# Attention of a two-layer vision tower on eight cores: scores in row tiles, one maximum per group of heads, image ends laid over the next image, slot norm moved to the experts

## The chip, the cores and the metric

The kernel runs on the 8 cores of one Trainium2 chip, each core with 8 of the 64 images. The time is the device time of the slowest core, in microseconds. An engine is named as in the profile: PE is TensorE's matmuls and PEld its weight loads, DVE is VectorE, ACT is ScalarE, POOL is GpSimd, SP is SyncE, which issues most DMAs.

## What is computed

Per image of 196 tokens (two tiles of 98) and width 192: patch embedding, a test-time-training attention, a mixture of four experts, then the two parts that the change touches, a causal attention with sinks (12 heads of 16) and a soft mixture of 64 experts with 16 slots each.

```
att = jnp.einsum('bhqd,bhkd->bhqk', q, k) * scale
att = jnp.where(causal[None, None], att, -jnp.inf)
att = jnp.concatenate([sink_col, att], axis=-1)
att = jax.nn.softmax(att, axis=-1)[..., 1:]
y = jnp.einsum('bhqk,bhkd->bhqd', att, v)
y = (y @ W_proj + b_proj) * rezero
...
logits = jnp.einsum('bmd,npd->bmnp', x, phi_n)
D = jax.nn.softmax(logits, axis=1)
C = jax.nn.softmax(logits.reshape(bsz, m, n * p), axis=-1)
Xs = jnp.einsum('bmd,bmnp->bnpd', x, D)
hdn = _layernorm(Xs, ln_g[:, None, :], ln_b[:, None, :])
hdn = jnp.einsum('bnpd,ndh->bnph', hdn, w1) + b1[:, None, :]
hdn = jax.nn.gelu(hdn, approximate=False)
Ys = jnp.einsum('bnph,nhd->bnpd', hdn, w2) + b2[:, None, :]
Y = jnp.einsum('bsd,bms->bmd', Ys, C)
```

## The kernel before

The program has three stages on each core. The first ("tm", up to about 255 us) makes tokens, the first attention and its experts. The second ("ad") runs, per image, the causal attention and the slot logits and sums. The third ("exp") runs the 64 experts in 16 steps of four over the slots of all 8 images and mixes the results back to tokens. Between the second and third there is a barrier of all engines. The order of work on each engine is written out by hand, engine by engine; the engines meet only at semaphores, and each runs its own list in order.

**Attention stage.** `body(m, n, f)` runs the attention of image m beside the dispatch (logits, softmax over tokens, slot sums) of image n = m-1, and the front of image f = m+1. The heads come in 4 groups of 3. `scores` multiplies q by k per head: q of each head stands in rows of its own of a 96-row tile `qT[:, g, j]` that is zero elsewhere, so that the whole tile of keys `kT` can be streamed against it; two more matmuls add the causal mask. `peaks` on VectorE takes the maxima per head, `weights_exp` on ScalarE the exponentials, `turn_scores` on TensorE the transposes, `weightsT_out` on ScalarE the copies back, `values` on TensorE the products with v. After group 3 come `turn_back`, `attended`, `turn_y`, `project`, `add_residual`, `d_layernorm`, `d_turn_x`: the image's end. The dispatch has 4 quarters of 256 slots: `logits`, `col_peaks`, `d_exp`, `turn_weights`, `d_weights_out` (ScalarE), `slot_sums`, and on VectorE `slot_stats` and `slot_norm`, which normalise the slots on their way to `slot_in`; POOL takes the power -0.5 (`slot_root`). SP stores the slots to memory (`slots`). The row maximum over all slots goes `tokens_max`, `turn_max`, `rows_max`, `spread_max`, `less_row_max`, `mix_exp`. `tail` is the dispatch of the last image.

**Expert stage.** Step k on TensorE is `turn(k + 1)` (transposes of x), `hidden(k)`, `output(k - 1, 0)`, `output(k - 1, 1)`; from `FIRST_MIX` on, a `mix_round` (tokens from two tiles of y, one image) stands ahead of each half of output. VectorE applies the expert's gain and shift in `take_xT`, takes the outputs with `take_y` and sums mixes with `add_mix`. ScalarE sends y through a DMA into the layout of slots (`move_y`), POOL adds the bias (L2049); only then can a mix read the tile. SP loads x, w_1 and w_2 into 4, 4 and 3 buffers.

## Time and profile before

| | us |
|---|---|
| runs shown | 815.46 and 822.82, median 819.14 |
| the profiled execution | 810.08 |
| its span, slowest core (7) | 808.3 |
| spans of the cores | 793.6 to 808.3 |
| PE busy, share of the span | 722.8 (89%) |
| DVE | 484.1 (60%) |
| ACT | 323.6 (40%) |
| POOL | 167.7 (21%) |

The profile is one execution on the slowest core; "busy" is time with at least one instruction of that engine in work. PE's ends are modelled, so its share is no measure of peak. The granted clock is a share of 2.4 GHz. The start in a row of the timeline is in us from the span's start; a row merges neighbours of one line, and its second number is the time they took together. A window's row gives its bounds, its length, the busy time and instructions of the engines asked for (all five in the order PE, PEld, DVE, ACT, POOL), the granted clock, the busy share of the DMA engines and GB/s. A row of a group gives busy us and mean ns of one, then the idle time ahead of it and what ended it.

### The profile page before, as it was taken

Reading aid. Unit: us, or ns where it says so; the run is one execution under the profiler, and the core shown is the slowest. Engines: PE = TensorE matmul, PEld = TensorE weight load, DVE = VectorE, ACT = ScalarE, POOL = GpSimd, SP = SyncE. Lnnn points to the kernel's source line nnn. Section 1 sums busy time; section 2 is a strip of 40 time slices with the busy share of each in tenths; the row PEclk is TensorE's granted clock in tenths of the full one; section 3 lists DMA queues with packets and bytes.
Section 4 is the critical chain, followed back from the end, with each engine's and each line's share of the span. In section 5 each row is a group of like instructions: output and inputs, shape, how many; then the busy total and the mean of one; then the engine's idle time right before and its main releaser. Section 6 shows DMA issues by size and latency. Waiting matters only on the chain. (4 is left out here: it accounts for less than half of the span.)

```text
span 808.3 us, 13640 instructions; the slowest of 8 cores (793.6 to 808.3 us)
## 1 busy us (share of the span) xinstructions
PE 722.8 (89%) x5160; PEld 649.2 (80%) x5160; DVE 484.1 (60%) x1628; ACT 323.6 (40%) x876; POOL 167.7 (21%) x141
## 2 busy tenths in 40 slices
PE   4489999999989899999999999976799699799896
PEld 3368788888877697988888887966799699699895
DVE  4446766667665478888989898868333233223225
ACT  1133333333315375848566665743332213113111
POOL 3354365443420011111011111011001110110112
PEclk9879899999999999999999999988798889889888
DMA  9100000000003400010000010003899798699312
GB/s 207 41 11 1 11 11 11 1 0 1 1 1 90 157 1 1 40 41 2 40 2 40 2 41 1 40 2 116 243 272 284 223 249 232 156 238 232 83 47 73
DMA packets 44859, 65.51 MB, mean 81 GB/s; under 512 B 2641, under 2 KB 35191, under 8 KB 44504
## 3 DMA queue, kind: packets, MB, share of 16 engines
q1 hardware_dynamic: 35210, 58.19, 25.1%
q10 hardware_dynamic: 9584, 6.45, 4.0%
q8 instruction: 41, 0.67, 0.3%
q14 instruction: 24, 0.20, 0.1%
HBM read 50.84 MB, written 7.50 MB: 72 GB/s over the span
## 5 line engine op out<-in xcount | busy, mean ns | idle before, releaser
L2189 ACT ACTIVATE exp_hid<-exp_psum,expw_vectors 128x128 f32<-128x128 f32 x192 | 51.6, 403 | 146.1 <-PE exp_psum L2089 146.1
L2121 PE MATMUL exp_psum<-exp_y_tile,mix_weights 128*98 128x193 f32 x256 | 53.4, 365 | 15.6 <-POOL exp_y_tile L2049 15.6
L1550 ACT ACTIVATE ad_weights<-token_psum,ad_npk 98x98 f32<-98x98 f32 x192 | 60.0, 395 | 16.8 <-DVE ad_npk L1699 16.7
L2049 POOL TENSOR_TENSOR exp_y_tile<-exp_y_tile,exp_b 128x768 f32<-128x768 f32 x14 | 23.1, 1674 | 193.3 <-DMA exp_y_tile<-exp_y 193.3
L1342 PE MATMUL token_psum<-ad_kT,ad_qT 96*98 96x196 f32 (+1 forms) x384 | 63.1, 299 | 0.0
L2121 PEld LDWEIGHTS exp_psum<-exp_y_tile,mix_weights 128*98 128x98 f32 x256 | 45.8, 184 | 18.8 <-POOL exp_y_tile L2049 16.5
L2229 DVE COPY exp_y<-exp_psum 128x384 f32<-128x384 f32 x32 | 17.9, 558 | 70.6 <-PE exp_psum L2112 70.6
L1256 POOL TENSOR_TENSOR ad_s_rstd<-ad_s_veps,ad_mhalf 128x2 f32<-128x2 f32 x32 | 22.3, 695 | 180.4 <-DVE ad_s_veps L1765 180.4
L2112 PE MATMUL exp_psum<-expw_w,exp_hid 128*128 128x192 f32 x264 | 52.7, 358 | 0.0
L1409 PE MATMUL token_psum<-ad_d_xnT,ad_phi 96*128 96x196 f32 x256 | 51.6, 348 | 0.6 <-ACT ad_d_xnT L1575 0.6
L514 PE MATMUL token_psum<-tm_m_xnT,tm_moe 97*96 97x196 f32 (+1 forms) x256 | 52.0, 355 | 0.0
L1451 PE MATMUL token_psum<-ad_d_xn,ad_d_weights 98*128 98x193 f32 x256 | 50.6, 336 | 0.0
L528 PE MATMUL token_psum<-tm_moe,tm_hidT 97*98 97x192 f32 (+1 forms) x256 | 47.5, 327 | 3.2 <-DVE tm_acc L868 2.1
L2112 PEld LDWEIGHTS exp_psum<-expw_w,exp_hid 128*128 128x128 f32 x264 | 49.6, 213 | 0.6
L1409 PEld LDWEIGHTS token_psum<-ad_d_xnT,ad_phi 96*128 96x128 f32 x256 | 44.6, 201 | 1.9 <-ACT ad_d_xnT L1575 1.9
L528 PEld LDWEIGHTS token_psum<-tm_moe,tm_hidT 97*98 97x98 f32 (+1 forms) x256 | 41.1, 165 | 6.1 <-issue 6.0
L514 PEld LDWEIGHTS token_psum<-tm_m_xnT,tm_moe 97*96 97x96 f32 (+1 forms) x256 | 44.2, 177 | 2.0
L319 POOL TENSOR_TENSOR tm_zrstd<-tm_zvar,tm_mhalf 98x24 f32<-98x24 f32 x8 | 33.3, 4163 | 57.3 <-DVE tm_zvar L737 57.3
L1451 PEld LDWEIGHTS token_psum<-ad_d_xn,ad_d_weights 98*128 98x128 f32 x256 | 42.0, 192 | 1.8 <-issue 1.0
L1342 PEld LDWEIGHTS token_psum<-ad_kT,ad_qT 96*98 96x98 f32 x384 | 41.5, 166 | 1.7 <-ACT ad_weightsT L1559 0.2
L429 PE MATMUL token_psum<-tm_w_in,tm_xnT 96*98 96x384 f32 (+3 forms) x128 | 38.0, 445 | 2.1 <-DVEq L936 2.1
L2246 DVE TENSOR_TENSOR exp_acc<-exp_acc,exp_psum 98x386 f32<-98x386 f32 x16 | 8.9, 557 | 49.9 <-PE exp_psum L2121 49.9
(252 smaller groups left out, 1600.0 us busy)
## 6 DMA issues: line engine op xcount, KB each, us to landing
expw_w<-in_soft_w SPq DMA_DIRECT2D x19, 1152.0 KB, 13.7
exp_w<-in_soft_w SPq DMA_DIRECT2D x13, 1152.0 KB, 14.2
exp_y_tile<-exp_y ACTq DMA_DIRECT2D x64, 96.0 KB, 8.6
slots<-ad_slot_in SPq DMA_DIRECT2D x7, 768.0 KB, 3.3
expw_x<-slots SPq DMA_DIRECT2D x8, 384.0 KB, 12.2
exp_x<-slots SPq DMA_DIRECT2D x8, 384.0 KB, 11.4
tm_xp<-in_patches SPq DMA_DIRECT2D x8, 196.0 KB, 2.6
out<-exp_acc SPq DMA_DIRECT2D x8, 147.0 KB
```

The costliest lines, as they stand in the source:

```text
L319: nc.gpsimd.tensor_tensor(out[:], x[:], mhalf[:, 0:x.shape[1]], ALU.pow).then_inc(done, 1)
L429: mm = nc.tensor.matmul(o, xnT[f.b][0:K, c, t * TP:(t + 1) * TP], w_in[0:K, c, lo:hi], start=c == 0, stop=c == 1)
L514: mm = nc.tensor.matmul(HB[e % 2][0:DP, o * TOKENS:(o + 1) * TOKENS], w_1[0:K, c, e, o * DP:(o + 1) * DP], m_xnT[0:K, c], start=c == 0, st ...
L528: mm = nc.tensor.matmul(YB[0:TP, t * D:(t + 1) * D], hidT[e % 2][0:K, c, t * TP:(t + 1) * TP], w_2[0:K, c, e], start=c == 0, stop=c == 1)
L1342: nc.tensor.matmul(o, qT[:, g, j, t * TP:(t + 1) * TP], kT[:, g, 0:(t + 1) * TP], start=t == 0, stop=True, skip_group_check=True)
L1409: mm = nc.tensor.matmul(ps[0:128, cols_bank(n, q), s * TOKENS:(s + 1) * TOKENS], phi[:, c, (2 * q + s) * 128:(2 * q + s + 1) * 128], d_xnT ...
L1451: mm = nc.tensor.matmul(ps[0:128, sums_bank(n, q), s * (D + 1):(s + 1) * (D + 1)], d_weights[q % 2][:, t, s * 128:(s + 1) * 128], d_xn[n % ...
L1550: ins = nc.scalar.activation(weights[:, j, columns], ps[0:TP, j, columns], ACT.Exp, bias=npk[:, t, h:h + 1])
L2049: nc.gpsimd.tensor_tensor(slots, slots, b_2[:, tile].unsqueeze(1).to_broadcast([128, IMAGES // 2, D]), ALU.add).then_inc(y_ready, 1)
L2112: mm = nc.tensor.matmul(ps[0:ROWS, bank, parity * D:(parity + 1) * D], hid[k % 2][:, m, e], w_2[k % W2_BUFS][:, e, m], start=m == 0, stop= ...
L2121: mm = nc.tensor.matmul(ps[0:TP, bank, t * (D + 1):(t + 1) * (D + 1)], mix_weights[:, n, tile, tokens], y_tile[tile % Y_BUFS][:, n], start ...
L2189: ins = nc.scalar.activation(hid[k % 2][:, m, e], ps[0:128, HIDS + e, m * ROWS:(m + 1) * ROWS], ACT.Gelu, bias=b_1[:, k * GE + e, m:m + 1])
```

## The change

- **Row tiles.** `qT` and `kT` become one tile `qkT` without zero padding. The scores of a group are twelve passes of 32 rows, three heads in three row groups of the array and three banks; the mask matmuls follow for all three. One signal a group.
- **One maximum per group.** One reduction over 3 heads x 3 blocks of 98 columns, then a small one that also brings in the sinks.
- **Token maximum** from the kept logits by `tensor_tensor` maxima instead of strided reductions of PSUM.
- **Overlapped ends.** `body(m)` now holds the attention of image m, the end of image m-1's attention, the first two quarters of its dispatch and part of the others, the last slot sums of image m-2, and the projections of image m+1. v has two buffers. The banks are dealt anew.
- **Engines.** `d_weights_out` goes from ScalarE to VectorE. All three copies of transposed weights of a group stay on ScalarE, the third with a semaphore of its own.
- **Slot norm with the experts.** VectorE only copies sums and denominator to `slot_in`; `read_x` and `normalise_x` compute statistics and norm of x in the expert stage, POOL the power (`root_x`). TensorE's `turn` waits for `x_ready` instead of the load.
- **FIRST_MIX** goes from place 1 of step 5 to place 0 of step 6.

The core of the diff:

```diff
-    kT = sb("kT", [GH * SLOT, GROUPS, TOKENS])
-    qT = sb("qT", [GH * SLOT, GROUPS, GH, TOKENS])
-    v1 = sb("v1", [TP, TT, HEADS, SLOT])
+    qkT = sb("qkT", [GH * SLOT, GROUPS, 2 * TOKENS])
+    qT, kT = qkT[:, :, 0:TOKENS], qkT[:, :, TOKENS:2 * TOKENS]
...
+            else:
+                pe.wait_ge(pT_done, 2 * (n * GROUPS + g))
+                pe.wait_ge(pT_last, n * GROUPS + g)
+            for t, columns in ((0, slice(0, TP)), (1, slice(TP, CAUSAL))):
+                for j in range(GH):
+                    rows = slice(SLOT * j, SLOT * (j + 1))
+                    nc.tensor.matmul(ps[0:TP, j, columns], qT[rows, g, t * TP:(t + 1) * TP], kT[rows, g, 0:(t + 1) * TP],
+                                     start=t == 0, stop=True, skip_group_check=True)
             for j in range(GH):
-                h = g * GH + j
-                if h >= GH:
-                    pe.wait_ge(pT_done, n * HEADS + (h - GH + 1))
-
-                for t, o in ((0, ps[0:TP, j, 0:TP]), (1, ps[0:TP, j, TP:CAUSAL])):
-                    nc.tensor.matmul(o, qT[:, g, j, t * TP:(t + 1) * TP], kT[:, g, 0:(t + 1) * TP],
-                                     start=t == 0, stop=True, skip_group_check=True)
                 for m in (ps[0:TP, j, 0:TP], ps[0:TP, j, TOKENS:CAUSAL]):
                     mm = nc.tensor.matmul(m, ident_b[0:TP, 0:TP], mask_qk[:], start=False, stop=True, skip_group_check=True)
-                mm.then_inc(scores_psum, 1)
+            mm.then_inc(scores_psum, 1)
...
+        def body(m, bank_free=None):
+
+            R, P, F, G = m >= 2, m >= 1, m + 1 < IMAGES, m + 2 < IMAGES
+            if P: turn_qk(m)
+            if P: turn_back(m - 1)
+            if R: spread_max(m - 2)
+            if P: scores(m, 0)
+            if R: slot_sums(m - 2, 2)
+            if P: turn_y(m - 1)
+            if F: project_v(m + 1)
+            if P: project(m - 1)
             turn_scores(m, 0)
+            if bank_free is not None: bank_free()
+            if F: project_qk(m + 1, 1)
             scores(m, 1)
+            values(m, 0)
+            if F: project_qk(m + 1, 0)
+            if R: slot_sums(m - 2, 3)
+            if P: d_turn_x(m - 1)
             turn_scores(m, 1)
+            if P: logits(m - 1, 0)
             scores(m, 2)
+            values(m, 1)
+            if P: logits(m - 1, 1)
+            if P: turn_weights(m - 1, 0)
+            if P: logits(m - 1, 2)
+            if P: slot_sums(m - 1, 0)
             turn_scores(m, 2)
             scores(m, 3)
+            if P: logits(m - 1, 3)
+            if P: turn_weights(m - 1, 1)
+            if P: slot_sums(m - 1, 1)
+            values(m, 2)
             turn_scores(m, 3)
+            if P: turn_weights(m - 1, 2)
             values(m, 3)
+            if P: turn_weights(m - 1, 3)
+            if P: turn_max(m - 1)
+            if G: turn_x(m + 2)
...
+        def body(m):
+
+            R, P, F = m >= 2, m >= 1, m + 1 < IMAGES
+            if F: xnT_out(m + 1)
+            if P: qkT_out(m)
+            if P: yT_out(m - 1)
             weights_exp(m, 0)
             weightsT_out(m, 0)
+            if F: v_out(m + 1)
+            if R: mix_exp(m - 2)
             weights_exp(m, 1)
             weightsT_out(m, 1)
+            if P: d_xnT_out(m - 1)
+            if P: d_exp(m - 1, 0)
             weights_exp(m, 2)
             weightsT_out(m, 2)
+            y_raw_out(m, 0)
+            if P: d_exp(m - 1, 1)
+            if P: d_exp(m - 1, 2)
             weights_exp(m, 3)
             weightsT_out(m, 3)
+            if P: d_exp(m - 1, 3)
...
+            group = slice(g * GH, (g + 1) * GH)
+            dve.wait_ge(scores_psum, n * GROUPS + g + 1)
+            nc.vector.tensor_reduce(peak[:, group, 2:2 + CAUSAL // TP], ps[0:TP, 0:GH, 0:CAUSAL].rearrange("p h (b k) -> p h b k", k=TP),
+                                    AX_X, ALU.max, negate=True).then_inc(peaks_read, 1)
+            dve.wait_ge(peaks_read, n * GROUPS + g + 1)
+            nc.vector.tensor_reduce(npk[:, group], peak[:, group].rearrange("p h (t b) -> p h t b", t=TT), AX_X,
+                                    ALU.min).then_inc(npk_done, 1)
...
+        def d_weights_out(n, q):
+
+            dve.wait_ge(rows_psum, n * 4 + (q + 1))
+            if q >= 2:
+                dve.wait_ge(slots_psum, n * 4 + (q - 1))
+            nc.vector.tensor_copy(d_weights[q % 2][:].rearrange("p t s -> p (t s)"), ps[0:TP, rows_bank(n, q), 0:TT * QW]).then_inc(d_weights_done, 1)
+
+        def slot_out(n, q):
 
             dve.wait_ge(slots_psum, n * 4 + (q + 1))
-            raw = ps[0:128, sums_bank(n, q), 0:2 * (D + 1)].rearrange("p (s d) -> p s d", s=2)
-            for s in range(2):
-                nc.vector.bn_stats(s_stats[q % 2][:, s], raw[:, s, 0:D])
-            own.done(nc.vector.tensor_copy(s_den[q % 2][:], raw[:, :, D]))
-            own.settle()
-            own.done(nc.vector.tensor_tensor(s_den[q % 2][:], s_den[q % 2][:], s_den[q % 2][:], ALU.mult))
-            for s in range(2):
-                ins = nc.vector.bn_aggr(s_mv[q % 2][:, s], s_stats[q % 2][:, s])
-            own.done(ins)
-            own.settle()
-            nc.vector.scalar_tensor_tensor(s_veps[q % 2][:], s_den[q % 2][:], LN_EPS, s_mv[q % 2][:, :, 1], ALU.mult, ALU.add).then_inc(s_veps_done, 1)
-
-        def slot_norm(n, q):
-
-            dve.wait_ge(s_rstd_done, n * 4 + (q + 1))
-            if q == 0:
-                dve.wait_ge(stored, n * 16 + 16)
-            for s in range(2):
-                ins = nc.vector.tensor_scalar(slot_in[:, 2 * q + s], ps[0:128, sums_bank(n, q), s * (D + 1):s * (D + 1) + D],
-                                              s_mv[q % 2][:, s, 0:1], s_rstd[q % 2][:, s:s + 1], ALU.subtract, ALU.mult)
-            ins.then_inc(slots_done, 1)
+            if q == 0 and n > 0:
+                dve.wait_ge(stored, n * 16)
+            nc.vector.tensor_copy(slot_in[:, 2 * q:2 * q + 2].rearrange("p s d -> p (s d)"),
+                                  ps[0:128, sums_bank(n, q), 0:2 * (D + 1)]).then_inc(slots_done, 1)
...
-        FIRST_MIX = 5
+        FIRST_MIX = 6
         USES = 2 * STEPS_E + len(MIXES)
 
         def mixes_at(k, place):
 
-            at = 2 * (k - FIRST_MIX) + place - 1
+            at = 2 * (k - FIRST_MIX) + place
...
-                pe.wait_ge(x_in[k % W1_BUFS], (k // W1_BUFS + 1) * 16)
+                pe.wait_ge(x_ready, k + 1)
...
+            def read_x(k):
+
+                rows = x[k % W1_BUFS]
+                dve.wait_ge(x_in[k % W1_BUFS], (k // W1_BUFS + 1) * 16)
+                for e in range(GE):
+                    nc.vector.bn_stats(x_stats[k % 2][:, e], rows[:, e, 0:D])
+                nc.vector.tensor_tensor(x_veps[k % 2][:], rows[:, :, D], rows[:, :, D], ALU.mult).then_inc(stats_steps, 1)
+                dve.wait_ge(stats_steps, 2 * k + 1)
+                for e in range(GE):
+                    ins = nc.vector.bn_aggr(x_mv[k % 2][:, e], x_stats[k % 2][:, e])
+                ins.then_inc(stats_steps, 1)
+                dve.wait_ge(stats_steps, 2 * k + 2)
+                nc.vector.scalar_tensor_tensor(x_veps[k % 2][:], x_veps[k % 2][:], LN_EPS, x_mv[k % 2][:, :, 1], ALU.mult, ALU.add).then_inc(x_veps_done, 1)
+
+            def normalise_x(k):
+
+                rows = x[k % W1_BUFS]
+                dve.wait_ge(x_rstd_done, k + 2)
+                for e in range(GE):
+                    ins = nc.vector.tensor_scalar(rows[:, e, 0:D], rows[:, e, 0:D], x_mv[k % 2][:, e, 0:1], x_rstd[k % 2][:, e:e + 1],
+                                                  ALU.subtract, ALU.mult)
+                ins.then_inc(x_ready, 1)
...
+            read_x(1)
+            normalise_x(0)
+            normalise_x(1)
             take_xT(0)
             for b in range(Y_BUFS):
                 nc.vector.memset(y_tile[b][:, :, D:], 1.0)
             for k in range(STEPS_E):
                 if k + 1 < STEPS_E:
                     take_xT(k + 1)
+                if k + 2 < STEPS_E:
+                    read_x(k + 2)
                 for at in mixes_at(k, 0):
                     add_mix(at)
                 if k > 0:
                     add_mix(at)
                 if k > 0:
                     take_y(k - 1, 1)
+                if k + 2 < STEPS_E:
+                    normalise_x(k + 2)
```

What stands in a row on TensorE in the middle of an image of the attention stage (L1342 and L1345 are scores and masks, L1409 logits, L1354 the transposes of weights, L1451 slot sums, L1423 the transposes of column weights). Before:

```order
L1409 MATMUL token_psum<-ad_d_xnT,ad_phi 128x196 x4
L1342 MATMUL token_psum<-ad_kT,ad_qT 98x98
L1342 MATMUL token_psum<-ad_kT,ad_qT 98x196
L1345 MATMUL token_psum<-ad_mask_qk,ad_ident_b 98x98 x2
L1342 MATMUL token_psum<-ad_kT,ad_qT 98x98
L1342 MATMUL token_psum<-ad_kT,ad_qT 98x196
L1345 MATMUL token_psum<-ad_mask_qk,ad_ident_b 98x98 x2
L1342 MATMUL token_psum<-ad_kT,ad_qT 98x98
L1342 MATMUL token_psum<-ad_kT,ad_qT 98x196
L1345 MATMUL token_psum<-ad_mask_qk,ad_ident_b 98x98 x2
L1451 MATMUL token_psum<-ad_d_xn,ad_d_weights 128x193 x4
L1354 MATMUL token_psum<-ident,ad_weights 98x98 x9
```

And after, from the transposes of group 2 to the slot sums of quarter 1 (L1359 weights, L1346 scores, L1350 masks, L1436 logits, L1450 column weights, L1477 slot sums):

```order
L1359 MATMUL token_psum<-ident,ad_weights 98x98 x9
L1346 MATMUL token_psum<-ad_qkT 98x98 x3
L1346 MATMUL token_psum<-ad_qkT 98x196 x3
L1350 MATMUL token_psum<-ad_mask_qk,ad_ident_b 98x98 x6
L1436 MATMUL token_psum<-ad_d_xnT,ad_phi 128x196 x4
L1450 MATMUL token_psum<-ident,ad_col_weights 98x128 x4
L1477 MATMUL token_psum<-ad_d_xn,ad_d_weights 128x193 x4
```

The scores of three heads now stand together with their masks behind them, directly behind the transposes of the group before; the slot sums of a quarter stand directly behind its transposes.

On ScalarE the same place, after (L1587 and L1589 are copies of transposed weights, L1596 the copy of raw y, L1614 and L1617 `d_exp`, L1578 the exponentials of scores):

```order
L1587 COPY ad_weightsT<-token_psum 98x294 x2
L1589 COPY ad_weightsT<-token_psum 98x294
L1596 COPY ad_y_raw<-token_psum 96x392
L1614 COPY mix_weights<-token_psum 128x392
L1617 ACTIVATE ad_col_weights<-token_psum,ad_col_peak 128x196 x2
```

Before, the copy of d_weights (L1599) and one `d_exp` stood between the copies of a group and the next exponentials, and no copy of y stood there until group 3:

```order
L1559 COPY ad_weightsT<-token_psum 98x294 x3
L1599 COPY ad_d_weights<-token_psum 98x512
L1579 COPY mix_weights<-token_psum 128x392
L1590 ACTIVATE ad_col_weights<-token_psum,ad_col_peak 128x196 x2
L1550 ACTIVATE ad_weights<-token_psum,ad_npk 98x98
```

On VectorE in the expert stage, one step of mixes, before (L2207 and L2211 `take_xT`, L2244 `add_mix`, L2229 `take_y`):

```order
L2207 TENSOR_SCALAR exp_xT_a<-exp_psum,expw_vectors 128x128 x4
L2211 TENSOR_SCALAR exp_xT_b<-exp_psum,expw_vectors 128x128 x2
L2244 COPY exp_acc<-exp_psum 98x386
L2229 COPY exp_y<-exp_psum 128x384
L2244 COPY exp_acc<-exp_psum 98x386
L2229 COPY exp_y<-exp_psum 128x384
```

After (L2264 and L2268 `take_xT`, L2239 to L2246 `read_x`, L2301 `add_mix`, L2286 `take_y`, L2253 `normalise_x`):

```order
L2264 TENSOR_SCALAR exp_xT_a<-exp_psum,expw_vectors 128x128 x4
L2268 TENSOR_SCALAR exp_xT_b<-exp_psum,expw_vectors 128x128 x2
L2239 BN_STATS exp_x_stats<-expw_x 128x6 x4
L2240 TENSOR_TENSOR exp_x_veps<-expw_x 128x4
L2243 BN_AGGR exp_x_mv<-exp_x_stats 128x2 x4
L2246 SCALAR_TENSOR_TENSOR exp_x_veps<-exp_x_veps,exp_x_mv 128x4
L2301 COPY exp_acc<-exp_psum 98x386
L2286 COPY exp_y<-exp_psum 128x384
L2301 COPY exp_acc<-exp_psum 98x386
L2286 COPY exp_y<-exp_psum 128x384
L2253 TENSOR_SCALAR expw_x<-expw_x,exp_x_mv,exp_x_rstd 128x192 x4
```

The statistics stand behind `take_xT`, the scaling of x behind the last `take_y` of the step.

## Rows read from the trace of the kernel before

**Rows 1.** Windows of core 7, a middle image of the attention stage

```profile
360.00:397.50 37.50, 36.77 (x305) 31.84 (x304) 33.11 (x121) 24.11 (x67) 4.17 (x6) 1.00 0.06 23
```

**Rows 2.** Windows of TensorE in the expert stage, first core 0, then core 7

```profile
573.00:785.20 212.20, 197.53 (x1500) 0.92 0.79 212
...
573.00:785.20 212.20, 195.84 (x1434) 0.87 0.79 210
...
651.20:665.30 14.10, 14.10 (x97) 0.81 0.98 272
```

**Rows 3.** Groups of instructions, shapes kept apart

```profile
L1696 DVE TENSOR_REDUCE ad_peak<-token_psum 98x1 f32<-98x98 f32 x96 | 24.6, 256 | 10.3 <-PE token_psum L1345 9.7
...
L1745 DVE TENSOR_REDUCE ad_col_peak<-token_psum 128x2 f32<-128x392 f32 x32 | 17.8, 556 | 0.0
...
L1757 DVE BATCH_NORM_STATS2 ad_s_stats<-token_psum 128x6 f32<-128x192 f32 x64 | 19.9, 354 | 4.1 <-PE token_psum L1451 3.7
...
L1773 DVE TENSOR_SCALAR ad_slot_in<-token_psum,ad_s_mv,ad_s_rstd 128x192 f32<-128x192 f32 x64 | 27.6, 472 | 11.4 <-POOL ad_s_rstd L1256 11.3
...
L1599 ACT COPY ad_d_weights<-token_psum 98x512 f32<-98x512 f32 x32 | 18.8, 587 | 6.5 <-PE token_psum L1423 5.7
...
L1813 DVE TENSOR_TENSOR mix_weights<-mix_weights,token_psum 128x1568 f32<-128x1568 f32 x8 | 14.3, 1787 | 7.6 <-PE token_psum L1438 7.6
...
L82 DVE TENSOR_SCALAR ad_xn<-h,ad_mv,ad_rstd 98x192 f32<-98x192 f32 x16 | 5.3, 376 | 0.0
```

**Rows 4.** TensorE's timeline in that image: scores, values, and the image's end

```profile
366.50 0.67 PE L1342 MATMUL token_psum<-ad_kT,ad_qT 96*98 96x98 f32 x4
367.01 0.26 PE L1345 MATMUL token_psum<-ad_mask_qk,ad_ident_b 98*98 98x98 bf16 x2
367.10 0.71 PE L1342 MATMUL token_psum<-ad_kT,ad_qT 96*98 96x98 f32 x4
...
370.62 0.55 PE L1366 MATMUL token_psum<-ad_weightsT,ad_v 98*32 98x196 f32 x6
370.98 0.36 PE L1367 MATMUL token_psum<-ad_weightsT,ad_v 98*32 98x98 f32 x6
371.27 0.75 PE L1342 MATMUL token_psum<-ad_kT,ad_qT 96*98 96x98 f32 x4
...
386.06 0.54 PE L91 MATMUL token_psum<-ident,ad_y 98*96 98x98 f32 x4 [0.37 <-DVE ad_y L1728]
```

**Rows 5.** ScalarE's timeline in that image: d_exp, exponentials, copies of transposed weights

```profile
367.18 0.49 ACT L1579 COPY mix_weights<-token_psum 128x392 f32<-128x392 f32 x1
367.56 0.76 ACT L1590 ACTIVATE ad_col_weights<-token_psum,ad_col_peak 128x196 f32<-128x196 f32 x2
368.19 1.81 ACT L1550 ACTIVATE ad_weights<-token_psum,ad_npk 98x98 f32<-98x98 f32 x6
370.23 1.02 ACT L1559 COPY ad_weightsT<-token_psum 98x294 f32<-98x294 f32 x3 [0.23 <-PE token_psum L1354]
```

**Rows 6.** TensorE's timeline at the ends of the attention stage

```profile
281.47 2.73 PE L1328 MATMUL token_psum<-ident,ad_qk 98*96 98x98 f32 x16
...
541.02 0.89 PE L91 MATMUL token_psum<-ident,ad_d_xn 98*96 98x98 f32 x4 [2.64 <-DVE ad_d_xn L82]
...
567.04 1.08 PE L2063 MATMUL exp_psum<-ident,expw_x 128*128 128x128 f32 x4 [5.87 <-PEq L984]
```

**Rows 7.** Waits (total, times, longest) and timeline, expert stage

```profile
PE exp_psum L2121 <- POOL exp_y_tile L2049: 15.6, 3, 6.5
...
619.59 0.70 PE L2063 MATMUL exp_psum<-ident,exp_x 128*128 128x128 f32 x4
619.80 0.56 DVE L2229 COPY exp_y<-exp_psum 128x384 f32<-128x384 f32 x1 [1.80 <-PE exp_psum L2112]
...
625.04 2.22 PE L2112 MATMUL exp_psum<-expw_w,exp_hid 128*128 128x192 f32 x12
633.74 2.89 PE L2121 MATMUL exp_psum<-exp_y_tile,mix_weights 128*98 128x193 f32 x8 [6.48 <-POOL exp_y_tile L2049]
```

561 lines of the change are left out of this document (274 added, 287 removed).

## The prediction

> **What bounds the kernel now.** I read the windows by stage first, then TensorE's timeline inside one image, then the waits of the expert stage. In a middle image of the attention stage (37.5 us each) TensorE is busy 36.77 us, VectorE 33.11 and ScalarE 24.11, at granted clock 1.00 [rows 1]: TensorE bounds it, VectorE is close. Start to start, TensorE's rows of that image sum to about 35.7 us; the other 1.8 are gaps around its end, where the transposes of y wait for `attended` [rows 4] and those of d_xn for the norm. At both ends the stage is thin: image 1's q/k transposes start at 281.5, image 7's d_xn is transposed at 541.0, and the experts start at 567.0, after a barrier [rows 6]. In the expert stage TensorE is busy 195.8 of 212.2 us at a clock of 0.87 on core 7, the slowest, and 0.92 on core 0 [rows 2]; three waits for the biased y tiles take 15.6 us [rows 7]. So three things count: TensorE's work per image, the waits a new order makes, and the expert stage's gaps and clock.
>
> **Scores in row tiles.** Before, each head contracts over all 96 rows: four passes and two mask passes, and the next head starts 0.60 us on (0.64 behind the later ones), 1.9 us a group of three [rows 4]. The streaming part of a head is 0.49 us (the masks begin 0.51 us after it). After, three heads sit in three row groups. No row of before shows row tiles; the nearest are the value products, which use column tiles: twelve passes of the same 196 and 98 columns start at 370.62 and the next work at 371.27, 0.65 us where one after another they would take 3 x 0.49 = 1.47 [rows 4]. I take 0.65, plus 0.3 for six masks, plus 0.1 for changing the shape of the array twice more: 1.05 us a group, 0.85 less. Bounds: 0.9, and 2.0 if the tiles run one after another, which is worse than before.
> The nearest row shows 0.65 us for three tiles. The Trainium skill (TensorE: Matmul & The Clock Gate, Measured speedup vs the span model) gives 3.07 for four row tiles and 2.38 for three column tiles; 1.47/2.38 would make the products 0.62 us and the group 1.02. The same skill (TensorEngine Tiling (Array Packing), Key Properties) says that changing the tiling mode drains TensorE, which speaks against masks at full height behind each group; the 0.1 above is a guess at that from the value rows' tail.
> TensorE's own work becomes 35.7 - 4 x 0.85 = 32.3 us an image.
>
> **VectorE and ScalarE.** A VectorE reduction costs 0.256 us for 98 elements and 0.556 for 392, so about 1.02 ns an element [rows 3]; the one maximum over 882 is 1.07 us, with its small follower 1.24 a group, where three heads took 1.94: -2.8 us an image. Slot statistics and norm leave (per quarter 2 x 0.275 for the sums, 0.7 for the small ones, 0.86 for the norm, 2.1 us) and a copy of 0.56 comes: -6.2. The copies of d_weights come from ScalarE, 4 x 0.68: +2.7 (they cost ScalarE 0.587 each, -2.3 there). The q copies fall from 2.2 to 1.0, the token maximum from 3.5 to 2.0. VectorE: 33.1 - 2.8 - 6.2 + 2.7 - 1.2 - 1.5 = 24.1; ScalarE 24.1 - 2.3 - 1.0 = 20.8. Neither can bound an image; their order can.
>
> **The waits the new order makes.** I laid out one middle image: TensorE in its new order with the start-to-start times of its old rows, VectorE and ScalarE behind it. Durations: exponentials of a group 1.81 us, three copies of transposed weights 1.02, d_exp 1.1 with its copy [rows 5]; 0.2 from a last pass to its reader. TensorE then waits: 1.0 at logits(0), since the copy of d_xnT stands behind group 1's copies on ScalarE; 0.5 at scores(3) for the copies of group 2; 0.5 at logits(3) for d_exp(1), which stands on ScalarE behind those copies; 0.9 at slot_sums(1), whose weights VectorE copies only after logits(3)'s peak; 0.2 at values(3), 0.5 at turn_weights(3), 0.3 at the next turn_qk, which waits for the last d_weights, and 0.1 for the q/k copies. Sum 4.0: 36.3 us against 37.5. ScalarE's in-order queue is what eats the saving: it sits idle between group 2's exponentials and TensorE's transposes while d_exp(1) is ready behind. Bounds: 32.3 if all are hidden, 38.0 if each is half as long again.
>
> **The two ends of the attention stage.** Image 0's attention runs alone until 281.5 now, with its tail (y back, projection, d_xn) at the end. After, that tail moves into image 1. A bare group is 1.05 + 0.1 + 1.24 + 1.9 (exponentials with the last transposes) + 0.7 = 5.0 us against 4.7; three groups from 257 (3 us later than now for image 1's projections) and the last values give 273.4, 8 us earlier. Image 1 has no older slot sums: 34.2. Images 2 to 5: 4 x 36.3. Image 6: 36.0. Image 7 projects nothing: 33.5. That ends at 522.3. Then image 7's own tail: transposes back, 1.2 for attended, two older slot sums that wait for slot_out(2) behind the 1.79 us subtraction [rows 3], projection, norm: d_xn is transposed 11 us on, at 533.3, against 541.0. From there to the barrier now 26.0 us [rows 6]; the last quarter's chain loses statistics, power and norm (2.9 us for a copy of 0.56): 23.6. The experts' block starts at 556.9, **10.1 earlier**. Body bounds: +11 and -28 on it.
>
> **The slot norm with the experts.** At entry nothing covers it: two read_x at 4 x 0.28 for the sums and 0.9 for the rest, POOL's power 0.7 in parallel, normalise_x at 3 x 0.29 + 0.38 = 1.25 us (128x192 sums and 98x192 scaling in [rows 3]), twice before the first copy of xT. The first products start **5.5 us** later; x for steps 2 and 3 lands before VectorE gets there.
> In the steady steps the 3.3 us fit beside VectorE's work, but not their place: VectorE does take_y(k-1, 1), then normalise_x(k+2), and TensorE's next instruction behind output(k-1, 1) is turn(k+2), which waits for it. Now TensorE runs on at 619.59 while VectorE begins the y copy at 619.80 [rows 7]; so the gap is 0.21 + 0.48 + 1.25 + 0.05 = **2.0 us in each of 13 steps, +26**. Bounds: 1.5 if the y copy is waited for in part, 2.6 if the scaling runs at the 0.47 us that reads of PSUM take [rows 3]. The statistics themselves stand ahead of add_mix and wait for an x that was asked for a step before; a landing of 12 us reaches VectorE in time, one over 17 would not.
>
> **The mixes half a step later.** The three waits of 15.6 us end when the y tiles are biased [rows 7]; at 625.04 only one half output stands between the hidden products and the mix. From place 1 of step 5 to place 0 of step 6 another half output, a turn and a hidden stand ahead, about 8.5 us at the rows' pace, over the 6.5 waited: **-15.6**. One mix moves from the steps to the end, which changes the place and not the sum.
>
> **The clock of the expert stage.** Work at full clock is 195.8 x 0.87 = 170.4 us on core 7. Dense steps with mixes go at 0.81 [rows 2]; after each long gap it is 1.00 for a while. With 2 us idle in every 14 the load falls by a seventh. I take 0.92, what core 0 was granted for the same work [rows 2]: 170.4/0.92 + 26 = 211.2 against 212.2, **-1.0** for gaps, stalls and clock together. Bounds: clock 1.00, 196.4 (-15.8); 0.81, 236.4 (+24.2).
>
> **Sum.** On the profiled execution (810.1 us, of which 808.3 span): -10.1 + 5.5 - 1.0 = -5.6, 804.5. The median shown is 1.011 times that execution: **813.5 us**. About 2% (16 us) is what a measurement of this kernel can tell from no change.
>
> **Rivals.**
> 1. The waits in the images are hidden better than my layout says. For it: before, the same engines leave TensorE 1.8 us of waits an image with VectorE at 88%, and VectorE now has 9 us to spare. Against: the four waits that come from ScalarE's order. At 32.8 us an image the seven bodies save 24 more: 780 on the profile's scale, 789.
> 2. Slower: in the expert stage the clock stays low and the 26 us are paid in full. For it: the dense row at 0.81. Against: core 0's 0.92 and the 1.00 after gaps. It decides from a mean clock under 0.86; at 0.81 the stage is 25.2 us longer than forecast: 829.7, 839. The same page of the Trainium skill (TensorE: Matmul & The Clock Gate, the note on the peak-current limiter) says that dense matmuls on three cores of a die hold the die at 13/16 while the load lasts; by it the whole stage would run at 0.81 and this rival would be the result. The rows agree with the level and not with its lasting.
> 3. The row tiles don't overlap: 2.0 us a group, 3.8 more an image, about 27 in all: 831, 841. The column tiles speak against it.
> 4. The gaps let the clock go to 1.00: -14.8 more, 790, 798.5.
>
> **Chances.** Forecast 0.48; rival 1 0.2; rival 2 0.12; rival 3 0.1; rival 4 0.1. Faster by over 2% (below 803): rival 1, most of 4, a little of the forecast's spread, 0.30. Slower (over 835.5): rivals 2 and 3 less their mild forms, 0.18. Within: 0.52. The range takes in rival 1 and rival 2: 787 to 840; the forecast's own is 802 to 826.
>
> **What the profile after would show.** Twelve score passes and six masks inside about 1.05 us. An image period near 36.3, with gaps at logits(0), scores(3), slot_sums(1). The experts' block near 557 and its first hidden products 11 us later. No wait for y tiles; instead TensorE's turn waiting about 2 us a step for x that VectorE scales. A clock near 0.92 there. I am wrong if VectorE's place in line or ScalarE's does not matter, if the tiles run in turn, or if the clock follows something else than TensorE's idle time.

## The result: slower by 3%

| | before | forecast | after |
|---|---|---|---|
| median of the timed runs, us | 812.4 (10 runs) | 813.5 | 837.1 (11 runs) |
| ratio to before | | 1.00 | 1.031, 95% interval 1.028 to 1.035 |
| profiled execution, of it span | 810.1, 808.3 | 804.5, 802.7 | 835.4, 833.6 |
| q/k transposes of image 1 start | 281.5 | 273.4 | 276.4 |
| image 7's d_xn transposed | 541.0 | 533.3 | 546.7 |
| experts' block starts | 567.0 | 556.9 | 571.6 |
| first hidden products | 573.0 | 568.4 | 582.3 |
| last half output done | 785.2 | 779.6 | 807.8 |

In some executions, also of kernels with hardly a wait in the expert stage, two or more neighbouring cores are granted a lower clock than the rest; medians here are of all runs, ratios and intervals of the runs without that, and where only one was left no ratio is given.

The time lies in the forecast's range, but the forecast was "no change", and the kernel is slower by more than 2%. Of the 30.9 us between forecast and span, 14.7 arise in the attention stage, 14.3 in the expert steps, the rest at the entry and the end.

The windows of core 5, the slowest after, answer to [rows 1, 2]: a middle image, image 1, and the expert steps. Columns: stretch, length, busy time of PE, PEld, DVE, ACT and POOL, granted clock, DMA share, GB/s.

```profile
354.38:391.13 36.75, 33.14 (x302) 27.66 (x303) 25.16 (x61) 20.04 (x59) 1.39 (x2) 1.00 0.06 22
276.43:317.62 41.19, 37.35 (x284) 30.21 (x283) 22.16 (x55) 18.96 (x58) 1.39 (x2) 0.83 0.00 1
582.27:807.81 225.54, 192.45 (x1425) 183.99 (x1425) 104.32 (x337) 52.88 (x193) 37.30 (x28) 0.91 0.73 190
```

A middle image is 0.5 us shorter than before (37.23 from transposes to transposes, where the prediction took 37.5), and TensorE is idle for 3.6 us of it, where the window of before had 0.7. Image 1 takes 4.4 us more than its neighbours, at a mean clock of 0.83. The steps take 225.5 us for the 212.2 of before.

These are the slowest cores, and before, the cores lay far apart. There the steps took 200.9 to 203.2 us on cores 0 to 3 and 206.9 to 212.0 on cores 4 to 7; the forecast was worked out on core 7, the longest, with the clock of core 0. After they took 218.5 to 225.9. The steps of core 0 before (length, TensorE's busy time, granted clock, DMA share, GB/s):

```profile
573.20:774.40 201.20, 186.53 (x1434) 0.92 0.82 221
```

Core by core the stage has become 7 to 25 us longer, 13.3 between the two slowest.

TensorE's timeline at a group of scores answers to [rows 4]: twelve 32-row passes, six masks, then the next work.

```profile
393.78 0.76 PE L1346 MATMUL token_psum<-ad_qkT 32*98 32x98 f32 x12
394.47 0.47 PE L1350 MATMUL token_psum<-ad_mask_qk,ad_ident_b 98*98 98x98 bf16 x6
394.78 0.40 PE L1477 MATMUL token_psum<-ad_d_xn,ad_d_weights 98*128 98x193 f32 x1
```

From 393.78 to 394.78 is 1.00 us, against 1.9 before. TensorE's waits in the same image (total, times, longest):

```profile
PE token_psum L1436 <- ACT ad_d_xnT L1607: 1.0, 1, 1.0
PE token_psum L1477 <- DVE ad_d_weights L1775: 0.8, 1, 0.8
PE token_psum L1346 <- ACT ad_weightsT L1589: 0.7, 1, 0.7
PE token_psum L1332 <- DVE ad_d_weights L1775: 0.3, 1, 0.3
PE token_psum L1376 <- ACT ad_weightsT L1589: 0.3, 1, 0.3
PE token_psum L1450 <- ACT ad_col_weights L1617: 0.2, 1, 0.2
```

The first is logits(0), the second slot_sums(1), the third one scores, and so on: 3.3 us, mostly as laid out. The timeline at the end of the stage answers to [rows 6]; the block now begins with VectorE's statistics of x:

```profile
546.74 0.89 PE L91 MATMUL token_psum<-ident,ad_d_xn 98*96 98x98 f32 x4 [3.27 <-DVE ad_d_xn L82]
...
571.62 1.14 DVE L2239 BATCH_NORM_STATS2 exp_x_stats<-expw_x 128x6 f32<-128x192 f32 x4 [3.95 <-PEq L980]
...
576.38 1.11 PE L2097 MATMUL exp_psum<-ident,expw_x 128*128 128x128 f32 x4 [10.54 <-DVE expw_x L2253]
```

In the expert stage TensorE's waits, which answer to [rows 7], are of one kind. No wait for a y tile is left, and 33.1 us stand in 14 places ahead of `turn`, for `normalise_x`:

```profile
PE exp_psum L2097 <- DVE exp_x L2253: 19.1, 8, 4.8
PE exp_psum L2097 <- DVE expw_x L2253: 14.0, 6, 3.6
```

Nine of them are the 2.05 us that VectorE's place in line makes, one at the entry is shorter, four are longer. The longest, in the timeline (TensorE behind it, VectorE, GpSimd):

```profile
653.01 4.00 DVE L2253 TENSOR_SCALAR exp_x<-exp_x,exp_x_mv,exp_x_rstd 128x192 f32<-128x192 f32 x4
653.28 3.32 POOL L2083 TENSOR_TENSOR exp_y_tile<-exp_y_tile,exp_b 128x768 f32<-128x768 f32 x2 [5.79 <-DMA exp_y_tile<-exp_y]
657.06 1.11 PE L2097 MATMUL exp_psum<-ident,exp_x 128*128 128x128 f32 x4 [4.80 <-DVE exp_x L2253]
657.97 0.42 PE L2100 MATMUL exp_psum<-ident,exp_x 128*128 128x128 f32 x1
```

VectorE's four scalings take 4.00 us instead of the usual 1.25 while GpSimd adds the bias to a y tile; and behind the wait TensorE runs at half clock (a transpose in 0.42 us; 0.27 at full clock).

### The profile page after: what moved, and what is told of

Same layout as the page of the kernel before. It is cut to its first block and busy times, and to the rows that moved or that the text cites. A ratio compares the mean times of both kernels' runs of the same rounds, so it can differ in the third digit from the quotient of the medians.

```text
span 833.6 us, 13485 instructions; the slowest of 8 cores (824.8 to 833.6 us)
## 1 busy us (share of the span) xinstructions
PE 704.2 (84%) x5160; PEld 617.0 (74%) x5160; DVE 473.8 (57%) x1382; ACT 293.3 (35%) x820; POOL 160.2 (19%) x127
## 5 line engine op out<-in xcount | busy, mean ns | idle before, releaser
L1578 ACT ACTIVATE ad_weights<-token_psum,ad_npk 98x98 f32<-98x98 f32 x192 | 56.3, 392 | 29.8 <-DVE ad_npk L1713 29.8
L1436 PE MATMUL token_psum<-ad_d_xnT,ad_phi 96*128 96x196 f32 x256 | 55.0, 365 | 8.5 <-ACT ad_d_xnT L1607 7.5
L1436 PEld LDWEIGHTS token_psum<-ad_d_xnT,ad_phi 96*128 96x128 f32 x256 | 46.7, 209 | 12.3 <-ACT ad_d_xnT L1607 9.2
L1477 PE MATMUL token_psum<-ad_d_xn,ad_d_weights 98*128 98x193 f32 x256 | 48.7, 332 | 7.0 <-DVE ad_d_weights L1775 6.1
L2286 DVE COPY exp_y<-exp_psum 128x384 f32<-128x384 f32 x32 | 17.9, 558 | 57.8 <-PE exp_psum L2146 57.8
L1477 PEld LDWEIGHTS token_psum<-ad_d_xn,ad_d_weights 98*128 98x128 f32 x256 | 41.9, 190 | 11.0 <-DVE ad_d_weights L1775 8.1
L2155 PE MATMUL exp_psum<-exp_y_tile,mix_weights 128*98 128x193 f32 x256 | 48.8, 343 | 0.7 <-DVE exp_acc L2303 0.7
L2146 PE MATMUL exp_psum<-expw_w,exp_hid 128*128 128x192 f32 x264 | 46.6, 330 | 0.0
L1257 POOL TENSOR_TENSOR ad_d_rstd<-ad_d_veps,ad_mhalf 98x2 f32<-98x2 f32 x8 | 5.6, 696 | 200.3 <-DVE ad_d_veps L76 200.3
L2146 PEld LDWEIGHTS exp_psum<-expw_w,exp_hid 128*128 128x128 f32 x264 | 43.6, 191 | 0.5
L2069 POOL TENSOR_TENSOR exp_x_rstd<-exp_x_veps,exp_mhalf 128x4 f32<-128x4 f32 x16 | 16.3, 1017 | 142.1 <-DVE exp_x_veps L2246 142.1
L1710 DVE TENSOR_REDUCE ad_peak<-token_psum 98x9 f32<-98x882 f32 x32 | 34.4, 1077 | 11.5 <-PE token_psum L1350 11.4
L1587 ACT COPY ad_weightsT<-token_psum 98x294 f32<-98x294 f32 x64 | 23.0, 413 | 46.1 <-PE token_psum L1359 45.9
L1756 DVE TENSOR_REDUCE ad_col_peak<-token_psum 128x2 f32<-128x392 f32 x32 | 18.1, 566 | 36.7 <-PE token_psum L1436 36.7
## 6 DMA issues: line engine op xcount, KB each, us to landing
exp_w<-in_soft_w SPq DMA_DIRECT2D x13, 1152.0 KB, 13.3
```

What stands on the lines that cost most here:

```text
L1436: mm = nc.tensor.matmul(ps[0:128, cols_bank(n, q), s * TOKENS:(s + 1) * TOKENS], phi[:, c, (2 * q + s) * 128:(2 * q + s + 1) * 128], d_xnT ...
L1477: mm = nc.tensor.matmul(ps[0:128, sums_bank(n, q), s * (D + 1):(s + 1) * (D + 1)], d_weights[q % 2][:, t, s * 128:(s + 1) * 128], d_xn[n % ...
L1578: ins = nc.scalar.activation(weights[:, j, columns], ps[0:TP, j, columns], ACT.Exp, bias=npk[:, h, t:t + 1])
L1710: nc.vector.tensor_reduce(peak[:, group, 2:2 + CAUSAL // TP], ps[0:TP, 0:GH, 0:CAUSAL].rearrange("p h (b k) -> p h b k", k=TP), AX_X, ALU. ...
L2146: mm = nc.tensor.matmul(ps[0:ROWS, bank, parity * D:(parity + 1) * D], hid[k % 2][:, m, e], w_2[k % W2_BUFS][:, e, m], start=m == 0, stop= ...
L2155: mm = nc.tensor.matmul(ps[0:TP, bank, t * (D + 1):(t + 1) * (D + 1)], mix_weights[:, n, tile, tokens], y_tile[tile % Y_BUFS][:, n], start ...
```

## The experiments

Each ratio is to the kernel before, run beside it on the same chip. The medians of the kernel before range from 798 to 816 us over the chips used here, so kernels of different batches are compared by their profiles' stretches. Medians of all runs, ratios as said above:

| kernel | us | before beside it | ratio, 95% interval |
|---|---|---|---|
| norm_early | 798.5 | 815.7 | 0.988, 0.976 to 1.000 |
| no_norm | 804.8 | 815.7 | 0.971, 0.956 to 0.986 |
| before_mix_later | 776.2 | 815.7 | 0.962, 0.953 to 0.970 |
| act_order | 827.2 | 815.7 | 1.017, 1.001 to 1.032 |
| gap_filled | 836.9 | 798.4 | 1.048, 1.046 to 1.050 |
| filler | 832.8 | 798.4 | 1.042, 1.040 to 1.045 |
| heads_in_turn | 978.3 | 798.4 | none given |
| combo | 787.1 | 798.4 | 0.980, 0.976 to 0.985 |
| after_again | 865.4 | 800.1 | none given |
| gap_half | 827.1 | 800.1 | 1.033, 1.031 to 1.036 |
| no_bias | 827.0 | 800.1 | 1.035, 1.030 to 1.040 |
| combo_x_early | 780.1 | 800.1 | 0.974, 0.970 to 0.977 |
| att_norm | 807.1 | 798.3 | 1.010, 1.009 to 1.012 |
| combo_dve_copy | 832.1 | 798.3 | 1.041, 1.036 to 1.045 |
| before_mix_x | 776.3 | 798.3 | 0.971, 0.969 to 0.974 |

after_again is the changed kernel itself:

> The changed kernel unchanged, beside the next three on the same chip, since the time of the kernel before differed between the chips of the earlier runs (798 to 816 us). If the change costs the same everywhere, its ratio is 1.028 to 1.035; if what it costs is clock, and that differs by chip, the ratio is another, up to the 1.045 that the kernel with filled gaps had.

The one execution of it that would count for a ratio took 831.3 us, 1.04 of the 800.1 beside it. The two comparisons, 1.031 and 1.04, say that the cost of the change depends on the chip, as the kernel before varies more (798 to 816) than the changed one (831 and 837).

### VectorE's place in line

norm_early moves one call:

```diff
                 if k + 2 < STEPS_E:
                     read_x(k + 2)
+                    normalise_x(k + 2)
...
-                if k + 2 < STEPS_E:
-                    normalise_x(k + 2)
```

> The changed kernel, with VectorE scaling the x of step k+2 right behind its statistics instead of behind the second y copy of step k-1. In the trace of the changed kernel TensorE waits 33.1 us in 14 places of the expert stage for this scaling. Theory 1 (it is only VectorE's place in line): the waits go, nothing else moves, 837 - 31 = about 806 us. Theory 2 (the clock gives part of it back): the 192 us of work of the stage, done at a mean granted clock of 0.91 between gaps, fall to about the 0.87 that the kernel before had there without them, +9 us: about 815. Theory 3 (the scaling now delays the copies of the mixes and of y behind it): under 10 us gained, 827 or more.

Windows of its expert steps, and of the one stretch that was slow (length, TensorE's busy time, granted clock, DMA share, GB/s):

```profile
588.25:770.70 182.45, 175.28 (x1426) 0.98 0.87 235
...
655.00:662.00 7.00, 6.53 (x25) 0.57 0.92 322
```

The steps take 182.5 us for 225.5, 43 less, where the waits were only 33.1. Theory 2 is refuted the other way round: with the waits gone the clock rises, to 1.00 in nearly every stretch of ten microseconds. The longest wait left is one of 4.38 us, where VectorE stood before a late x and took the mix late:

```profile
650.66 1.14 DVE L2239 BATCH_NORM_STATS2 exp_x_stats<-expw_x 128x6 f32<-128x192 f32 x4 [5.17 <-DMA expw_x<-slots]
...
655.47 2.86 PE L2155 MATMUL exp_psum<-exp_y_tile,mix_weights 128*98 128x193 f32 x8 [4.38 <-DVE exp_acc L2301]
```

no_norm leaves out statistics, root and scaling, and so computes something else; it only bounds what they cost:

```diff
-                pe.wait_ge(x_ready, k + 1)
+                pe.wait_ge(x_in[k % W1_BUFS], (k // W1_BUFS + 1) * 16)
```

> The changed kernel without the slots' norm: the experts take the slots as they are (statistics, root and scaling of x are left out). It bounds what the norm costs in its new place, the entry of the stage with it: the 33.1 us of waits and some 5 us before the first products, 837 - 37 = 800 us if the clock stays at 0.91 in the stage, 809 if it falls to 0.87. If it comes out within 3 us of the kernel with the scaling moved forward, the entry costs nothing; I expect 5 us between them.

Its steps take 176.9 us at 0.99, 5.6 less than norm_early's, and from d_xn to the first products it takes 31.4 us where norm_early takes 36.2: the entry costs 4.8. Its timed runs scattered (783 to 819 us), and the intervals of the two overlap.

### The later mixes alone

before_mix_later is the kernel before with one edit (and the two counts that follow from it):

```diff
-        FIRST_MIX = 5
+        FIRST_MIX = 6
...
-            at = 2 * (k - FIRST_MIX) + place - 1
+            at = 2 * (k - FIRST_MIX) + place
```

> The kernel before with one edit: the mixes start half a step later, as in the changed kernel. Its three waits for y tiles were 15.6 us. Theory 1 (waits add up): they go whole, 812 - 15.6 = 797 us. Theory 2 (the clock gives it back: dense steps without those gaps are granted 0.81 to 0.87): between 803 and 812. Theory 3: a tile comes still later than half a step, and waits of 2 to 4 us stay at each of the three places: 802, with those waits in the trace.

All three theories miss: it gains 3.8%, 31 us, on this chip. On core 7 the steps are 35.6 us shorter, 34 without the mix that moved to the end (1.4 us), more than twice the 15.6 of waits. Core 7 of before is the extreme case: on cores 0 to 3 the steps go from 200.9 to 203.2 us down to 172.9 to 174.4, which is 25 to 29 without the mix, for 13.0 to 14.4 of waits. And before_mix_x, which has the same edit, ran beside a kernel before of 798.3 us and gains 22.0. Windows of its expert steps and of one step on core 7, against 0.87 and 0.81 in [rows 2]:

```profile
574.68:751.28 176.60, 173.90 (x1426) 0.99 0.92 252
651.00:665.00 14.00, 14.00 (x111) 1.00 1.08 311
```

The same dense products on all eight cores, without a gap in the second window, are granted 1.00. So density by itself does not make the 0.81 of [rows 2]. The Trainium skill (TensorE: Matmul & The Clock Gate, the note on the peak-current limiter) says that dense matmuls on three cores of a die (four of the chip's eight cores) take the whole die to this level and hold it there while the load lasts; this trace disagrees, with 1.00 for 170 us.

Nor do a core's own gaps make the 0.81. In the kernel before, core 7 has it from 606.4 to 621.0, where TensorE had had no gap since one of 0.72 us at 580 and the first long wait was still ahead:

```profile
606.40:621.00 14.60, 14.60 (x103) 0.81 1.09 265
```

In every trace that has this level here, neighbouring cores (0 and 1, 2 and 3, and so on) have it together, to some tenths of a microsecond. In after_again cores 2 and 3 were granted 0.81 for some 140 us of the expert stage, while core 0, with the same gaps in its order, had none. Cores 2 and 0 in the same window:

```profile
690.00:705.00 15.00, 14.39 (x96) 0.81 0.80 211
690.00:705.00 15.00, 12.95 (x118) 1.00 0.64 175
```

What answers to a core's own waits is 0.50. The steps of before had 0.81 for 45 us on cores 0 to 3 and for 72 to 94 on cores 4 to 7, those of before_mix_later on none. So waits on some core may still help to call it; what does stays open.

This prices the clock. The steps' work at 1.00 is 176.6 less 2.7 of waits, 173.9. After, 225.5 less 33.1 of waits is 192.4: **18.5 us are clock**. Up to 4.9 of them are 0.81, which core 5 had for 26.3 us; on cores 2 and 3, which had none in their steps, the work took 187.6 and 187.3, so the 0.50 behind the waits alone costs 13 to 14 us. Before (with one mix more, 1.4) the clock cost 212.2 - 16.3 - 175.3 = 20.6 on core 7 and 186.5 - 175.3 = 11.2 on core 0.

### Filling the gap

gap_filled and gap_half put spare products ahead of `turn`'s wait, eleven and five:

```diff
+                if k > 1:
+                    for _ in range(5):
+                        nc.tensor.matmul(ps[0:128, XT_B, 256:448], ident[:], ...)
                 pe.wait_ge(x_ready, k + 1)
```

> The changed kernel with eleven spare products of 192 columns (about 0.165 us each, 1.8 us) ahead of each of TensorE's transposes of x from step 2 on, so that most of the 2.05 us wait for VectorE's scaling is spent at work. The waits as such stay. Theory 1 (an idle TensorE is what lets its clock fall in the stage): the steps behind a 2.05 us wait run at 1.00, only the three or four longer waits still cost clock; the 192 us of work at 0.91 become about 180, 837 - 12 = 825 us. Theory 2 (dense work is what lowers the clock, as I had taken it in the prediction): the stage becomes denser and its clock falls to 0.87 or less, +8 us or more: 845. If the clock has to do with neither, 837.

> The kernel with filled gaps once more with five spare products instead of eleven: they took 0.34 us each and not 0.165, so eleven were 3.74 us and overran the 2.05 us wait by 1.7; five are 1.7 us and fit in it. Theory 1 (idleness lets the clock fall; a wait that is filled costs its own length and nothing else): the stage runs at 1.00 but for the places where VectorE's scaling takes longer than 1.25 us; the waits stay, the 18 us that the lower clock cost the changed kernel go: 0.978 of the changed kernel. Theory 2 (only the overrun kept it at 1.00): the clock stays near 0.91 and the time that of the changed kernel.

A spare product took 0.34 us, so the eleven overran; even so, with 1.7 us more in each of 14 steps the stage took 224.7 us against 225.5, at 0.99. With five, window and waits:

```profile
585.56:799.50 213.94, 200.45 (x1566) 0.98 0.77 202
```

```profile
PE exp_psum L2100 <- DVE expw_x L2256: 7.8, 6, 2.8
PE exp_psum L2100 <- DVE exp_x L2256: 5.7, 7, 1.8
```

Fill (14 x 1.79) and waits are 38.6 us, 5.5 more than the waits of the changed kernel since five scalings fell together with GpSimd's additions (2.22 to 3.65 us for 1.25); the rest, 175.3, is work at nearly full clock. Theory 1 holds for the clock: only the place of the spare products was filled, and 0.91 became 0.98. The stage is 11.6 us shorter instead of 18.

### GpSimd over VectorE

no_bias lets GpSimd add one column instead of the bias, and so leaves out part of the computation:

```diff
-                    slots = y_tile[tile % Y_BUFS][:, n:n + IMAGES // 2, 0:D]
+                    slots = y_tile[tile % Y_BUFS][:, n, 0:1]
```

> The changed kernel without GpSimd's addition of the second bias to the y tiles (one column of one slot in its place, so that the order of events stays): it leaves out part of the computation. In the changed kernel's trace VectorE's scaling of x takes 4.00, 2.75, 1.99 and 1.40 us instead of 1.25 exactly where GpSimd's 3.31 us addition lies over it. Theory 1 (the two engines hinder each other, and those four waits are where the clock falls furthest): every scaling takes 1.25 us, TensorE's waits fall from 33.1 to about 28, the clock rises to 0.94 or more, 10 us less than the changed kernel. Theory 2 (late x is what makes these waits long): they stay above 3 us.

VectorE's scalings grouped, of the changed kernel:

```profile
L2253 DVE TENSOR_SCALAR exp_x<-exp_x,exp_x_mv,exp_x_rstd 128x192 f32<-128x192 f32 x32 | 13.5, 485 | 2.2 <-POOL exp_x_rstd L2069 1.1 <-DVE exp_y L2286 0.5
```

and of no_bias:

```profile
L2252 DVE TENSOR_SCALAR exp_x<-exp_x,exp_x_mv,exp_x_rstd 128x192 f32<-128x192 f32 x32 | 10.0, 376 | 2.2 <-POOL exp_x_rstd L2069 1.1 <-DVE exp_y L2285 0.3
```

Mean 376 ns for 485; every set of four takes 1.25 us and no wait is over 2.05. The waits are 27.9 us, the steps 211.0 at 0.96, 14.5 shorter than on core 5 of the changed kernel: 5 us of waits and 9 of clock, of which up to 4.9 are the 0.81 of that core. Beside the six cores of after_again without it, on the same chip (215.8 to 222.1 us), it is about 8, of which 4.6 are waits. Late x is not what made the waits long. The Trainium skill (SBUF — State Buffer, SBUF: two separate sides) says that VectorE and GpSimd share a port pair and that an instruction that needs it holds it to its end while the other engine is blocked. The trace agrees: of the four scalings in 4.00 us the second and third took 1.77 and 1.73, and each ended 0.12 us behind one of GpSimd's two additions.

### ScalarE's order

```diff
             weights_exp(m, 1)
+            if P: d_xnT_out(m - 1)
             weightsT_out(m, 1)
-            if P: d_xnT_out(m - 1)
             if P: d_exp(m - 1, 0)
             weights_exp(m, 2)
+            if P: d_exp(m - 1, 1)
             weightsT_out(m, 2)
             y_raw_out(m, 0)
-            if P: d_exp(m - 1, 1)
```

> The changed kernel with two moves in ScalarE's order of an image: the copy of d_xnT ahead of the copies of group 1's transposed weights, and the second exponential of the slot logits ahead of the copies of group 2's. Theory 1 (ScalarE's order makes the waits): the 1.0 us at logits(0) goes, and turn_weights(1) and slot_sums(1) come earlier; an image takes 35.0 to 35.6 us instead of 36.75, 837 - 7 x 1.4 = 827 us. Theory 2 (a copy that is put first delays the copies behind it, and TensorE waits at scores(2) or scores(3) for these instead): the period stays within 0.3 us of 36.75, 835 to 839 us.

Windows of image 1 and of a middle image:

```profile
278.56:316.01 37.45, 34.74 (x285) 0.87 0.00 1
351.21:386.41 35.20, 32.75 (x302) 1.00 0.06 23
```

The wait at logits(0) goes, 1.55 us an image, and image 1 falls from 41.2 to 37.5 here and to 35.2 to 35.4 on five of the eight cores. Its fall to 0.50, from 293.7 to 303.9 in the changed kernel, is gone on all eight; what three cores still lose is a longer fall of image 0. Theory 1 holds.

filler adds three spare products at each of three places:

```diff
+            if m == 1: fill(3)
             if P: logits(m - 1, 0)
...
+            if m == 0: fill(3)
             turn_scores(m, 2)
...
+            if m == 0: fill(3)
             turn_scores(m, 3)
```

> The changed kernel with three spare products of 196 columns (about 1 us) in TensorE's order at three places: in image 0's attention ahead of the transposes of groups 2 and 3, and in image 1 ahead of logits(0), where it waits 0.9 us for the copy of d_xnT. Theory 1 (the waits at the stage's thin start let the clock fall to 0.50, at 267 and again at 293 us): both stretches at half clock go, image 0 ends 3 us earlier and image 1 takes 37 us instead of 41.2, 837 - 7 = 830 us. Theory 2 (the fall has another source): the spare products change nothing or cost 1 to 3 us, image 1 stays above 40 us.

On the profiled core (4) image 1 takes 38.7 us and image 0 stays at 34.3: the clock falls 5 us later, at 271 instead of 266. On cores 5 and 6 it falls in neither. Images 0 and 1 of core 5:

```profile
243.40:275.60 32.20, 28.82 (x259) 1.00 0.51 154
275.60:310.60 35.00, 31.70 (x292) 1.00 0.01 1
```

That is 32.2 and 35.0 us for 34.3 and 41.2, the spare products included; in the changed kernel all eight cores fall in both images. So filled waits can take the fall away in both, and Theory 1 holds, though not on every core. The total hardly gains: image 7 then took 39.1 us for 34.3 on the profiled core, and six of the eight cores have a fall there that the changed kernel has not; no run shows why.

### The row tiles

heads_in_turn issues the same passes head by head:

```diff
-            for t, columns in ((0, slice(0, TP)), (1, slice(TP, CAUSAL))):
-                for j in range(GH):
+            for j in range(GH):
+                for t, columns in ((0, slice(0, TP)), (1, slice(TP, CAUSAL))):
                     nc.tensor.matmul(ps[0:TP, j, columns], ...)
-            for j in range(GH):
                 for m in (ps[0:TP, j, 0:TP], ps[0:TP, j, TOKENS:CAUSAL]):
```

> The changed kernel with the passes of a group of scores head by head, each head's masks, which take the whole height, behind its own two passes; the row tiles then can't run side by side. The group takes 1.00 us in the changed kernel. Theory 1 (the three heads in row groups run side by side, and that is the saving): 1.9 to 2.0 us a group as in the kernel before, 3.7 us more an image of which all lies on TensorE's path: a period of 40.4 us, 837 + 27 = 864. Theory 2 (the saving comes from the one semaphore and the shorter contraction, not from the overlap): under 1.4 us a group, a period of 38 or less, 846.

A group on core 2, the least slowed, and what follows it; TensorE is not idle from 399 to 415:

```profile
404.46 0.74 PE L1346 MATMUL token_psum<-ad_qkT 32*98 32x98 f32 x4
405.13 0.29 PE L1349 MATMUL token_psum<-ad_mask_qk,ad_ident_b 98*98 98x98 bf16 x2
405.35 0.74 PE L1346 MATMUL token_psum<-ad_qkT 32*98 32x98 f32 x4
...
407.14 0.69 PE L1375 MATMUL token_psum<-ad_weightsT,ad_v 98*32 98x196 f32 x6
407.57 0.59 PE L1376 MATMUL token_psum<-ad_weightsT,ad_v 98*32 98x98 f32 x6
408.09 2.88 PE L1298 MATMUL token_psum<-ad_w_in,ad_xnT 97*98 97x384 f32 x4
```

The group takes 2.68 us, not 1.00 and not 1.9. An image without a fall of the clock takes 44.3, most take 51 or more, and so the kernel's time says more of the clock than of the passes. From 407.6 on the products run at half clock (four projections in 2.9 us, 1.5 elsewhere), though the profile shows no gap of TensorE. So idleness isn't the whole of it: passes of 32 rows, one after another, also come before a fall. That they cause it is not shown. Side by side they save 1.7 us a group against in turn, and 0.9 against full height.

### Corrected orders together

combo is act_order with this order in VectorE's steps:

```diff
                 for at in mixes_at(k, 0):
                     add_mix(at)
+                if k + 2 < STEPS_E:
+                    read_x(k + 2)
+                    if k < FIRST_MIX:
+                        normalise_x(k + 2)
                 if k > 0:
                     take_y(k - 1, 0)
                 for at in mixes_at(k, 1):
                     add_mix(at)
+                if FIRST_MIX <= k < STEPS_E - 2:
+                    normalise_x(k + 2)
                 if k > 0:
                     take_y(k - 1, 1)
```

> The changed kernel with ScalarE's two moves in the images and, in the expert stage, the statistics of x behind the first mix and its scaling ahead of the second y copy (ahead of the first one in the steps without mixes). Theory 1 (the two corrections add up, and with the waits gone the stage runs at clock 1.00): images at 35.2 us, first products at 573, 197 us from there on with no wait of 4 us at a mix: about 770 on the profile, 772 us, the fastest so far if the entry of the stage keeps its 5 us. Theory 2 (x lands too late for its scaling even there, since it is asked for behind a weight load): one or two waits of 2 to 5 us with half clock behind them: 780 or more.

combo_x_early also changes SP's queue:

```diff
-                    sp.wait_ge(xT_psum, k - W1_BUFS + 1)
-                    load_x(k)
+                if k + 1 < STEPS_E:
+                    sp.wait_ge(xT_psum, k + 1 - W1_BUFS + 1)
+                    load_x(k + 1)
```

> The kernel with both orders corrected, and with the x of step k+1 asked for ahead of the weights of step k on the sync queue instead of behind the second of them. In that kernel's trace two waits of 2.4 and 2.3 us are left behind late x, each with about 1.5 us of half clock behind it. Theory 1 (x stood behind weight loads in the queue): both waits go, 7 to 8 us less than that kernel, about 0.97 of the kernel before. Theory 2 (the stage's first steps are bound by the bandwidth, and an earlier x makes the weights later instead): the wait moves to the hidden products or the output products, same time within 3 us.

Its windows, a middle image and the expert steps:

```profile
352.86:388.06 35.20, 32.75 (x303) 1.00 0.06 23
574.57:751.90 177.33, 173.07 (x1426) 0.99 0.88 241
```

combo kept waits of 2.44 and 2.25 us. An earlier x removes the first. The second, now 2.80, is a scaling of 4.18 us, and so GpSimd's addition again. Against the changed kernel, 48 us of the steps are back.

combo_dve_copy adds to it the third copy of a group on VectorE, ahead of the next maximum:

```diff
+            last_turned(m, 0)
             peaks(m, 1)
```

> The kernel with all corrections and early x, and with the third copy of each group's transposed weights on VectorE instead of ScalarE (0.42 us each, 1.7 an image). In its images TensorE still waits 0.75 us at one scores and 0.3 at one values for ScalarE's last copy. Theory 1 (two engines share the copies, so the last one is ready 0.4 us sooner): these waits go, the period falls from 35.2 to about 34.2, 7 us in all: 0.965 of the kernel before. Theory 2 (VectorE's queue is not at hand when the last head is transposed): they are replaced by waits for VectorE, period 35 to 37, same time or slower.

```profile
PE token_psum L1346 <- DVE ad_weightsT L1709: 4.2, 3, 2.2
```

```profile
387.53 0.66 DVE L82 TENSOR_SCALAR ad_d_xn<-h,ad_d_mv,ad_d_rstd 98x192 f32<-98x192 f32 x2
388.10 0.46 DVE L1709 COPY ad_weightsT<-token_psum 98x294 f32<-98x294 f32 x1
390.64 1.08 DVE L1715 TENSOR_REDUCE ad_peak<-token_psum 98x9 f32<-98x882 f32 x1 [2.08 <-PE token_psum L1350]
```

The copy stands in VectorE's queue behind the rotation and the norm, and the scores behind it wait: 41.7 us an image at 0.92. Theory 2, and beyond its range. That all copies stay on ScalarE is right in this order of VectorE.

att_norm is act_order with early x and the slots' norm back in the attention stage, where statistics and scaling work on the copy in SBUF:

```diff
             if F: rotate_sums(m + 1)
+            if R: slot_norm(m - 2, 2)
             if R: slot_out(m - 2, 3)
+            if R: slot_stats(m - 2, 3)
```

> The restructured attention with ScalarE's order corrected, and the slots' norm back in the attention stage: VectorE takes the statistics of each quarter from its copy in SBUF and scales it there, about 2.1 us a quarter, 8.4 an image, on top of the 25.0 us that it is busy in an image of 35.2. The experts take x as it comes, asked for early. Theory 1 (VectorE has the room and the norm hides): period within 0.5 us of 35.2, no extra 5 us at the entry of the experts and no late scaling there: 768 to 772 us, the fastest. Theory 2 (33.4 us of 35.2 is too full: its copies for TensorE come late): a period of 37 to 38, and the last image's chain 3 us longer: 785 us, slower than with the norm at the experts.

Its middle image, window and TensorE's longest wait:

```profile
357.67:395.51 37.84, 33.32 (x302) 27.60 (x303) 31.22 (x93) 20.13 (x59) 4.32 (x6) 1.00 0.06 22
```

```profile
PE token_psum L1500 <- DVE ad_d_weights L1798: 1.9, 1, 1.9
```

The images take 37.8 to 40.3 us, and image 7's d_xn is transposed at 568.3 against 537.7 in combo_x_early. Theory 2: the norm is better at the experts, by 1.010 to 0.974.

before_mix_x is before_mix_later with combo_x_early's edit of SP's queue.

> The kernel before with the later mixes and with x asked for one step earlier on the sync queue; attention and slot norm as before. The kernel with the later mixes alone had one wait of 2.0 us for x and a clock of 1.00 in the stage. If that wait goes: 774 us or less, 0.965 of the kernel before on this chip or lower if before is slow here. Against the kernel with all corrections (780 us beside 800): if the restructured attention (35.2 us an image against 37.2) is worth what its period says, 14 us, less 6 us for the entry, this one is the slower by 5 us; in the traces so far they end within 1 us of each other, which says that the image 1 and the late end of the attention stage eat it.

The wait for x goes; its only wait in the steps is one of 0.7 us, and the time is that of before_mix_later. At 776.3 us against 780.1 in the batch ahead it is level with combo_x_early or slightly ahead: spans of 771.7 and 776.2, ratios of 0.971 and 0.974.

## Why the prediction was wrong, step by step

- **Scores in row tiles**: right, 1.00 us against 1.05. The column tiles were the right row to go by. The price of tiles in turn was given as 2.0 and is 2.68.
- **The waits in an image**: forecast 4.0, measured 3.3, and each but those at logits(3) and for the q/k copies where it was put. VectorE's 25.2 us and ScalarE's 20.0 were close to the 24.1 and 20.8 forecast. TensorE's own work is 33.1, not 32.3, so the period is 36.75 instead of 36.3: 2.6 us over images 2 to 6 and 0.8 in image 7. That ScalarE's order makes them act_order confirms; of the 4.0, two moves give back 1.55.
- **The thin start**, a step that failed. Image 0 was given 5.0 us a group and had up to 5.65, with the clock at 0.50 from 266 us on: 3.0 us. Image 1 was given 34.2 for its missing slot sums and took 41.2: 7.0 us. I had the clock in the sum for the experts only. With the waits filled and no fall (filler, core 5) the two images take 32.2 and 35.0, and with one order changed image 1 takes 35.2 (act_order, core 0): some 8 of the 10.0 us were the clock behind the waits.
- **The end of the stage**: 11.0 to d_xn as forecast; 24.9 from there to the block instead of 23.6.
- **Entry**: the first products came 10.7 us behind the block's start, forecast 11.5.
- **VectorE's place in line**: mechanism right, size too small: 33.1 us in 14 places against 26 in 13. The term left out is GpSimd's addition over the scaling, 5 us of the waits by no_bias.
- **The y-tile waits**: gone whole, as said. Their removal was priced at 15.6 us; before_mix_later shows 34 on core 7 and 25 to 29 on cores 0 to 3, and before_mix_x 22 in timed runs.
- **The clock of the expert stage**, the step that failed in its mechanism. It read 0.81 as what dense steps cost, and idle time as relief, so that 26 us of new gaps bought back 10.6 us of work (195.8 to 185.2). It is the reverse: without gaps 1.00 (before_mix_later, norm_early), with 2.05 us gaps filled 0.98 (gap_half), with them 0.91 to 0.93. The mean of 0.91 was close to the 0.92 assumed, and still the work took 192.4. Half of the 7.2 us between them is that the work at full clock is 173.9 (before_mix_later) and not 170.4, which came from a mean clock over a window with 16 us of gaps; half is that the work was done at 173.9/192.4 = 0.90. The waits are the other 7.1 of the steps' 14.3.
- **The end**: one mix went from the steps to the end, 1.4 us, as said, but the end was left at its old length and came out 2.7 longer.

So of the 30.9 us, 10.0 are images 0 and 1, most of it their clock, 7.2 the work of the steps, 7.1 their waits, and the rest small terms. Rival 2, slower by way of the stage's clock, had the sign, with the opposite cause; that its 839 lies beside the measured 837.1 is luck. What stays open: what calls 0.81 on pairs of cores, why the fall of the clock in image 0 went on two cores and was at most put off on the others when the waits were filled, and whether 32-row passes in turn cause a fall.

## What to carry to other kernels

Price a wait of TensorE at its length and at the clock behind it, and read the price from more than the slowest core: here 13 to 15.6 us of waits cost 22 to 34, and some 33 cost 46 to 52. When an engine's order gets a new step that TensorE waits for, put it where its data are ready and not where the code ends the round: one moved call was worth 43 us of the steps. And before combining two halves, run the small one alone: of this change the mixes half a step later, a few edited lines, are worth 3 to 4%, no less than everything together once it is mended.

## What the runs showed of the hardware

Eight cores with dense f32 products held 1.00 for 170 us (before_mix_later). A granted clock of 0.81 came to neighbouring cores in pairs at the same time, in the middle of work without a gap too (core 7 of before, 606.4 to 621.0), and left other cores at 1.00 (after_again, cores 2 and 0). In the changed kernel, with waits of 2.05 us and more in nearly every step, the steps spent 23 to 34 us at 0.50, the waits included; with the waits filled (gap_half) it was 5 to 12. A head's four passes took 0.67 us at 32 rows in turn where they took 0.51 at 96 rows [rows 4], and were followed by half clock (from 407.6) without a gap in the profile. VectorE's scaling from SBUF to SBUF stood still while GpSimd added two tensors from SBUF: 4.00 us for 1.25.
